# Reordering around the tensor engine in a four-layer image network: search, clips and convolutions in the sampling stage, statistics and expansion in the branch stage

## The diff under test

In the sampling stage, `farthest` goes from the end of the image before into chunk 1 of the image itself, `reaches` from chunk 1 to 2, and `clip` of the next image three instructions or so earlier in chunk 3. On TensorE the convolution in chunk 1 goes one row later, and the wait for the buffer of a convolution is split between its two banks; on ScalarE `middle` of chunk 3 goes ahead of `conv_input`. Some first loads of the stages go ahead of the weights. The z1 pass gets four input buffers instead of two, its statistics stay in an on-chip tile (no store, no load), and the coefficients are read from where they are computed. In the second pass two chunks of image m + 2 (not m + 1) are expanded behind the second half of image m.

```diff
@@ -704,6 +704,21 @@
 
         @block.sync
         def _(sp):
+            def image(m):
+                return A["x1"].rearrange("i (e c) t -> (i e) c t", c=C)[bass.ds(m, 1)].rearrange("m c t -> (m c) t")[:, 0:H * FR]
+
+            def image_ahead(m):
+                flat = ahead[:].rearrange("p y x -> p (y x)")
+                for h in range(2):
+                    at = (1 - h) * FR
+                    sp.dma_start(flat[h * C:(h + 1) * C, at:at + H * FR], image(m)).then_inc(s_ah, 16)
+
+            def coefficients_ahead(m):
+                sp.dma_start(aheadc[:], cfs[:, bass.ds(m, 1), :].rearrange("p m k -> p (m k)")).then_inc(s_ah, 16)
+
+            for h in range(2):
+                sp.dma_start(mvs[h * C:(h + 1) * C], A["mv1"].rearrange("i (e c) k -> c (i e) k", c=C)).then_inc(s_w, 16)
+            image_ahead(0)
             for dst, src in ((ident, A["c_ident"]), (avg, A["c_avg"]), (dif, A["c_dif"]), (wc, A["w_c"]), (bc, A["b_c"]), (col_lo, A["c_col_lo"]),
                              (col_hi, A["c_col_hi"])):
                 sp.dma_start(dst[:], src).then_inc(s_w, 16)
...
             def load_raw(m):
                 for h in range(2):
                     at = (MG - HR * h) * FR
                     sp.dma_start(raw[h * C:(h + 1) * C, at:at + H * FR], image(m)).then_inc(s_raw, 16)
                 sp.dma_start(rawc[:], cfs[:, bass.ds(m, 1), :].rearrange("p m k -> p (m k)")).then_inc(s_raw, 16)
 
+            sp.wait_ge(s_cf, 1)
+            coefficients_ahead(0)
             sp.wait_ge(s_zero, 1)
-            sp.wait_ge(s_cf, 1)
-            load_ahead(0)
             load_raw(0)
             sp.wait_ge(s_xd, 1)
-            load_ahead(1)
+            image_ahead(1)
+            coefficients_ahead(1)
 
             def body(i, first, last):
                 for p in range(2):
                     m = 2 * i + p
                     if not last:
                         sp.wait_ge(s_xd, m + 2)
-                        load_ahead(m + 2)
+                        image_ahead(m + 2)
+                        coefficients_ahead(m + 2)
                     sp.wait_ge(s_x2, m + 1)
                     for h in range(2):
                         dst = A["x2"][bass.ds(m, 1)].rearrange("m c h t -> (m c) h t")[:, h, :]
@@ -769,8 +773,8 @@
                 if first:
                     if q == 0:
                         pe.wait_ge(s_xc, m + 1)
-                    wait(pe, s_off, 2 * (CH * m + q))
                     for k in range(2):
+                        wait(pe, s_off, 2 * (CH * m + q) - 1 + k)
                         y = 2 * RC * q + RC * k
                         for x in range(3):
                             pe.matmul(banks[k], wc[:, x, :], xc[:, y:y + RC, x:x + W], start=(x == 0), stop=False)
@@ -847,13 +851,13 @@
                                 pe.wait_ge(s_row, 4 * N + r - 2)
                             pe.wait_ge(s_prod, 5 * N + r + 1)
                             row_sum(c, r, terms[:, (5 * c + r) % 4], None if r == 0 else dy[:, RC * c + r - 1:RC * c + r - 1 + RC, :])
-                            if r == 1 and c == 1:
+                            if r == 1 and c == 2:
                                 pe.wait_ge(s_read, m + 1)
                             if r == 1 and not start:
                                 finish(CH * m if c else CH * m - CH, c - 1 if c else 3)
-                            if follows and c in (1, 2) and r in (1, 3):
-                                convolve(*ahead_of, first=(r == 1), second=(r == 3))
-                            if r == 4 and c == 0:
+                            if follows and c in (1, 2) and r in (3 - c, 5 - c):
+                                convolve(*ahead_of, first=(r == 3 - c), second=(r == 5 - c))
+                            if r == 4 and c == 1:
                                 spread_far(m)
@@ -953,9 +957,9 @@
                     shares(m, p, 3)
                     if follows:
                         offsets(m + 1, 1 - p, 3)
+                    middle(N + 3, p, 3)
                     if not last:
                         conv_input(m + 2)
-                    middle(N + 3, p, 3)
                     if follows:
                         shares(m + 1, 1 - p, 0)
 
@@ -1157,7 +1161,6 @@
                 dve.bn_aggr(mv2[:, p, :], st6[:].rearrange("p a b -> p (a b)")).then_inc(s_x2, 1)
 
             clip(0, 0)
-            farthest(0, 0)
 
             def stored(i, p, first):
 
@@ -1177,25 +1180,25 @@
                         products(m, p, c, 0)
                         if not (start and c == 0):
                             weigh(N4, before, 2)
-                        if c == 1:
+                        if c == 2:
                             reaches(m, p)
                         products(m, p, c, 1)
                         if not (start and c == 0):
                             weigh(N4, before, 3)
                         products(m, p, c, 2)
+                        if c == 1:
+                            farthest(m, p)
+                        if c == CH - 1 and not (last and p == 1):
+                            clip(m + 1, 1 - p)
                         products(m, p, c, 3)
                         weigh(CH * m, c, 0)
                         products(m, p, c, 4)
                         weigh(CH * m, c, 1)
-                        if c == CH - 1 and not (last and p == 1):
-                            clip(m + 1, 1 - p)
                         if c > 0:
                             output(m, p, c - 1, stored(i, p, first))
                         elif not start:
                             output(m - 1, 1 - p, 3, None)
                             complete(m - 1, 1 - p)
@@ -1211,6 +1214,7 @@
     RB = 7
     CH, LB = HR // RB, RB * W
     HS = HR * W
+    NX = 4
     with ExitStack() as ctx:
         def sb(name, shape, dt=F32):
             return ctx.enter_context(nc.sbuf_tensor("br_" + name, shape, dt))
...
@@ -1283,47 +1285,33 @@
 
         @block.sync
         def _(sp):
+                for h in range(2):
+                    sp.dma_start(x2[C * h:C * h + C, k, :], src[:, h, :]).then_inc(s, 16)
...
             for dst, src in ((ident, A["c_ident"]), (avg4, A["c_avg4"]), (dif4, A["c_dif4"]), 
                              (w1, A["w_1"]), (w2, A["w_2"]), (gb, A["gb12"])):
                 sp.dma_start(dst[:], src).then_inc(s_w, 16)
-            sp.dma_start(mvs[:], A["mv2"].rearrange("m p k -> p m k")).then_inc(s_w, 16)
-
-            def load(m, p, s):
-                src = A["x2"][bass.ds(m, 1)].rearrange("m c h t -> (m c) h t")
-                for h in range(2):
-                    sp.dma_start(x2[C * h:C * h + C, p, :], src[:, h, :]).then_inc(s[p], 16)
-                sp.dma_start(coef[:, p, :], cfs[:, bass.ds(m, 1), :].rearrange("p m k -> p (m k)")).then_inc(s[p], 16)
-
-            sp.wait_ge(s_zero, 1)
-            sp.wait_ge(s_cf, 1)
-
-            for p in range(2):
-                load(p, p, s_x2)
-
-            def body(i, first, last):
-                for p in range(2):
-                    m = 2 * i + p
-                    if not last:
-                        sp.wait_ge(s_xn, m + 1)
-                        load(m + 2, p, s_x2)
-                    sp.wait_ge(s_st1, 2 * CH * (m + 1))
-                    sp.dma_start(A["z1st"][bass.ds(m, 1)].rearrange("m p k -> (m p) k"), st[:, p, :]).then_inc(s_sto[p], 16)
-
-            pairs(sp, body)
-            for p in range(2):
-                sp.wait_ge(s_sto[p], 16 * NP)
-            sp.dma_start(z1st[:], A["z1st"].rearrange("m p k -> p m k")).then_inc(s_all, 16)
+            for m in range(2, min(NX, B)):
+                load(m, m, s_x2[m])
+            for m in range(NX, B):
+                sp.wait_ge(s_xn, m - NX + 1)
+                load(m, m % NX, s_x2[m % NX])
 
             sp.wait_ge(s_xn, B)
             for p in range(2):
-                load(p, p, s_x2b)
+                load(p, p, s_x2b[p])
 
             def body2(i, first, last):
                 for p in range(2):
                     m = 2 * i + p
                     if not last:
                         sp.wait_ge(s_xnb, m + 1)
-                        load(m + 2, p, s_x2b)
+                        load(m + 2, p, s_x2b[p])
 
                     sp.wait_ge(s_z2b, 2 * (m + 1))
                     for c in range(CH):
@@ -1379,6 +1367,8 @@
 
             for c in range(CH):
                 expand(0, 0, c)
+            for c in range(2):
+                expand(1, 1, c)
 
             for m in range(B):
                 p = m % 2
@@ -1396,66 +1386,66 @@
                                                a1[32 * j:32 * j + 32, p, HR * h + RB * c + y:HR * h + RB * (c + 1) + y, x:x + W],
                                                start=(tap == 0), stop=(tap == 8))
                     mm.then_inc(s_cv, 1)
-                    if m + 1 < B:
-                        for c in (2 * h, 2 * h + 1):
-                            expand(m + 1, 1 - p, c)
```

(132 more changed lines are left out.)

1 line of the change is left out of this document (removed).

## The computation

```python
x = x + attention(_gn(x), ...)                       # 7 x 7 shifted windows, 8 heads
x = x + deform_sample(_gn(x), L1_conv_kernel, L1_conv_bias)
x = x + branches(_gn(x), W1, gamma1, beta1, W2, gamma2, beta2, W3, gamma3, beta3)
x = x + quantise(_gn(x), L3_conv_embeddings)         # nearest of 256 codes

# deform_sample: a 3x3 convolution gives 2 offsets for each pixel and channel
offsets = lax.conv_general_dilated(x, kernel, (1, 1), 'SAME', ...) + bias
coords = offs + grid
c0 = jnp.clip(coords[..., 0], 0.0, w - 1)
c1 = jnp.clip(coords[..., 1], 0.0, h - 1)
lt = jnp.floor(coords); rb = jnp.ceil(coords); frac = coords - lt
vals_t = vals_lt + (vals_rt - vals_lt) * frac[..., 0]
vals_b = vals_lb + (vals_rb - vals_lb) * frac[..., 0]
mapped = vals_t + (vals_b - vals_t) * frac[..., 1]

# branches: 1x1 convolution to 32 x 4 channels (z1), a batch norm over all images
# (mean and variance of z1), relu (a1), 3x3 convolutions from 4 channels of each
# branch (z2), a second batch norm over all images, relu, a third product and norm
```

## Baseline

| what | value |
|---|---|
| time of the kernel before, median | 7026.99 us |
| the profiled execution's own time | 7043.08 us |
| its span in the profile | 7041.2 us |
| busy share of the span: PE, DVE, ACT, POOL | 81%, 70%, 50%, 38% |
| sampling, stretch 2400 to 4500 us: PE, DVE, ACT busy | 1852.17, 1511.08, 1219.37 us, granted clock 0.95 |
| z1 statistics, stretch 4850 to 4900 us: PE, DVE, ACT busy | 34.57, 37.05, 16.12 us, clock 0.83, DMA share 0.68, 149 GB/s |
| expansion and convolution, 5100 to 5400 us: PE, DVE, ACT busy | 270.23, 78.68, 90.16 us, clock 0.97 |

### Its profile

How to read it: one execution, slowest core, us unless ns; L and a number is a source line. 1 busy time by engine, 2 the same in 40 slices (tenths; PEclk the granted TensorE clock), 3 DMA queues, 4 the chain that set the end, 5 groups by cost and what they waited for, 6 DMA issues and landing times. The chain is left out here.

```text
span 7041.2 us, 228521 instructions
## 1 busy us (share of the span) xinstructions
PE 5688.9 (81%) x97635; PEld 3883.8 (55%) x97635; DVE 4946.3 (70%) x8246; ACT 3542.8 (50%) x5144; POOL 2689.6 (38%) x1572
## 2 busy tenths in 40 slices
PE   6888888888885888888888888885798868666665
PEld 4665666666663666666666666663455546333332
DVE  7888888788884777767777777776322236788887
ACT  5777777777774655555555555552222323111111
POOL 4766666666673121212121112110000000577777
PEclk9999999999998999999999999997899989666666
DMA  1101011011001232232223322326455555445544
GB/s 33 29 24 31 22 32 31 22 32 30 22 23 44 51 58 50 50 65 58 50 50 63 61 50 50 60 44 134 102 112 112 111 149 201 124 123 136 131 123 98
DMA packets 397908, 491.10 MB, mean 70 GB/s; under 512 B 313584, under 2 KB 349680, under 8 KB 378480
## 3 DMA queue, kind: packets, MB, share of 16 engines
q1 hardware_dynamic: 371312, 451.02, 27.7%
q0 software_dynamic: 25600, 25.74, 1.7%
HBM read 343.59 MB, written 132.90 MB: 68 GB/s over the span
## 5 line engine op out<-in xcount | busy, mean ns | idle before, releaser
L1886 POOL DMA_INDIRECT qu_code<-in_emb_t,qu_index x800 | 754.2, 943 | 1575.4 <-DVE qu_index L2012 1395.6
L1069 DVE TENSOR_TENSOR df_terms<-df_dxy,df_wt 128x1568 f32<-128x1568 f32 x512 | 994.7, 1963 | 0.0
L455 POOL TENSOR_TENSOR at_shifted<-at_score,at_smax 128x1568 f32<-128x1568 f32 x256 | 722.0, 2820 | 666.6 <-DVE at_smax L533 664.0
L975 POOL TENSOR_TENSOR df_dy<-df_xd 128x600 f32<-128x600 f32 x64 | 138.7, 2167 | 2044.6 <-PE df_ps L791 1998.5
L300 PE MATMUL at_psR<-at_ident,at_prob 128*128 128x128 f32 x4096 | 587.2, 291 | 276.1 <-POOL at_prob L460 119.0
L776 PE MATMUL df_ps<-df_xc,df_wc 128*128 128x392 f32 x1536 | 620.2, 559 | 175.3 <-ACT df_u L906 148.6
L460 POOL TENSOR_TENSOR at_prob<-at_prob,at_rsum 128x1568 f32<-128x1568 f32 x256 | 732.7, 2862 | 1.1 <-DVE at_rsum L541 1.1
L790 PE MATMUL df_ps<-df_terms,df_minus 64*64 64x196 f32 x5120 | 565.2, 336 | 152.7 <-DVE df_rows L1078 123.7
L300 PEld LDWEIGHTS at_psR<-at_ident,at_prob 128*128 128x128 f32 x4096 | 470.9, 147 | 355.2 <-ACT at_on L397 108.0
L1078 DVE TENSOR_TENSOR df_rows<-df_ps,df_wt 128x392 f32<-128x392 f32 x512 | 287.3, 561 | 485.5 <-PE df_ps L791 485.4
L890 ACT ACTIVATE df_u<-df_ps,df_bc 64x84 f32<-64x84 f32 (+3 forms) x768 | 259.8, 338 | 684.3 <-PE df_ps L782 534.5
(11 more groups left out here) (261 smaller groups left out, 13362.3 us busy)
## 6 DMA issues: line engine op xcount, KB each, us to landing
qu_z<-z SPq DMA_DIRECT2D x64, 1568.0 KB, 6.6
df_ahead<-x SPq DMA_DIRECT2D x64, 826.0 KB, 16.1
df_raw<-x SPq DMA_DIRECT2D x64, 826.0 KB, 12.0
br_x<-x SPq DMA_DIRECT2D x128, 392.0 KB, 5.1
z<-br_z SPq DMA_DIRECT2D x256, 196.0 KB
x<-at_frame SPq DMA_DIRECT2D x16, 1740.5 KB
at_xtok<-in_x SPq DMA_DIRECT2D x32, 784.0 KB, 7.9
x<-df_x2o SPq DMA_DIRECT2D x64, 392.0 KB, 4.0
```

What stands on the lines that cost most here:

```text
L455: nc.gpsimd.tensor_tensor(shifted[:], score[:, n % 2], smax[:, n % 2].unsqueeze(2).to_broadcast([P, 32, TOK]), ALU.subtract).then_inc(s_su ...
L1069: dve.tensor_tensor(terms[:, (5 * c + j) % 4].rearrange("p t (y x) -> p t y x", x=W), taps, wt[:, c % 2, 1].rearrange("p t (y x) -> p t y ...
L1886: pool.indirect_dma_start(out=code[0:rows, p, n, :], out_offset=None, in_=A["emb_t"], in_offset=bass.IndirectOffsetOnAxis(ap=index[0:rows, ...
```

## Expected

TensorE was taken to bound sampling and the second branch pass. Gains of 112 + 35 + 8 + 20 + 30 us made 205 us, less 20 for replacement waits: 6842 us predicted, range 6765 to 6940.

## Timing with the edit

Run time went down by 0.87%.

The changed kernel took 6975.61 us (median of 4 runs, 6962.1 to 6977.83), beside 7030.76 us for the kernel before in the same comparison (4 runs). The ratio is 0.9913, interval 0.989 to 0.9935: 55 us were won, where 185 were forecast, and the time lies outside the range.

What follows compares the result with a forecast made beforehand.

Steps and rivals of the forecast that it cites:

- TensorE bounds both stages, and only waits that end last for it are worth anything: Sampling and second branch pass: TensorE busy 1852.17 of 2100 us and 270.23 of 300 us, so only its idle rest is winnable.
- Sampling wins 112 us, since VectorE starts an image 3.4 us earlier and a split wait gives one more: Sampling: VectorE's start of an image moves some 3.4 us forward, the split wait gives about one more; 112 us won.
- The size of the 112 us: Sampling: 3.5 of the 4.5 us an image counted as won, times 32, giving 112 us.
- the two named waits of TensorE: Sampling: TensorE's waits for ScalarE's offsets, 125.9 us over 27 images, and for VectorE's weighed rows, 96.3 us.
- TensorE's wait for the offsets shrinks, since the search is a cause of it: Sampling, image start: the search of 3.40 us is a cause of VectorE's lateness, behind the offsets wait of 125.9 us.
- The z1 pass wins 35 us, its statistics on chip 8: Branch stage, z1 pass: falls from some 165 to about 130 us; statistics kept on chip save a wait of 8.0 us.
- Earlier expansion wins 30 us: Second branch pass: expanding earlier removes TensorE's 36.4 us of waiting for a1, and perhaps little more; counted as 30 us.
- Earlier loads at three stage starts win 20 us: The three stage starts: earlier loads save about 20 us.
- 20 us taken off for waits that take the place of those removed: Whole sum: 20 us deducted from the 205 us for waits that replace those removed.
- The strongest way to end slower: search and clips, 4.4 us, stand in TensorE's way: Sampling, chunks 1 and 3: search and clips stand between products TensorE wants, 32 times 4.4 us, about 7070 us; slower 0.03.

## Looking back

### Why the prediction was wrong

The change made the kernel 55 us faster, 7030.76 to 6975.61 us; 6842 us, 185 less, had been forecast. The main cause of the gap is one small piece of the reordering. After the search for an image's farthest offset, TensorE spreads its result by a small product, and VectorE reads it with six instructions of about 1 us in all. The reading was put into chunk 2 of the image ahead of the products that TensorE wants next, while the spreading stands at the end of chunk 1. At that border TensorE is the one behind, so VectorE could no longer run ahead of it: VectorE stood 3.83 us for TensorE, then TensorE stood 2.13 us for VectorE, and in part of the images TensorE's granted clock fell behind that, to 0.66 over 4 us in the one looked at. With the reading two products later, and TensorE's final sum one row later, the kernel took 6870.06 us, 106 us less (98 by the ratios to the kernel before); with the sum alone later it took 6977.49 us, nothing less.

- *TensorE bounds both stages, and only waits that end last for it are worth anything.* Right. It was busy 88% of sampling before and 89% after, and each experiment that took away one of its waits won time.
- *Sampling wins 112 us, since VectorE starts an image 3.4 us earlier and a split wait gives one more.* This is the step that failed. The stage took 2401.2 us before and 2401.7 us after for 31 images. What was left out is the new wait that the reading's place made. The search was looked at for its own length, 3.40 us, and it did fit where VectorE had idled; its consumer on VectorE was not followed to its new place. One chunk earlier, in the kernel before, the same reading had never waited, since VectorE was late there and the spreading had begun 4.5 us and more ahead of it in the image looked at. Moving the search and its reading in this way alone in the kernel before made it 98 us slower; putting them back alone in the changed kernel made that 79 us faster (6897.08 us; 63 by the ratios). So the other sampling changes were worth 72 us in the stage, and the move cost them.
- *The size of the 112 us.* With the reading placed later, sampling took 103 us less. That this is near 112 is in part luck, as only one of the two named waits of TensorE gave anything. Its wait for VectorE's rows fell from 3.6 to 1.8 us an image. The other 1.5 us of the 3.3 won in an image are a wait of 0.9 us for ScalarE, which the forecast did not name and which the change removed, and, by an estimate from TensorE's busy time, some 0.6 us less time for the same work, at a granted clock of 0.96 for 0.95.
- *TensorE's wait for the offsets shrinks, since the search is a cause of it.* It did not: 128.1 us over 27 images, against 125.9, and still 4.7 us an image with the reading placed later. It did shrink, to 3.3 us an image, when the search was put back at the end of the image before, so moving the search away did not help it. Relieved of the search, VectorE waits at the start of an image for ScalarE's weights, 3.4 us in the image looked at. A large part of the wait for the offsets hangs on 3.6 us in which VectorE executes nothing, when it reads two flags and branches at the completion of the image before. Without those the wait fell to 32.8 us over 29 images and the kernel to 6757.96 us. That was in the profile before (107.4 us of idle ahead of the completion, over 32 images) and not read.
- *The z1 pass wins 35 us, its statistics on chip 8.* Right, 42.4 and 7.9 us. VectorE's wait fell from 49.8 to 4.1 us, and the pass went at VectorE's own pace, 121.3 us for 256 operations that had been busy 124 us of 164. TensorE's granted clock rose from 0.83 to 0.99 there. Which part of the change did it is not shown: the four input buffers, the coefficients no longer loaded for each image (ScalarE's 110.5 us of waiting ended with that load) and the statistics no longer stored came together.
- *Earlier expansion wins 30 us.* It won 2.6, which is nothing beside a scatter of 18 us in the same pass. TensorE's 36.4 us of waiting for a1 did go, but the expansion half an image earlier also wants its input half an image earlier, while the load for it is issued at the same point as before, with only two buffers in that pass. ScalarE came to wait 193.9 us for loads and TensorE 24.6 us for ScalarE. With four buffers the pass took 679.7 us, 18 to 36 us less than with two: the size of the term was about right once the load kept pace.
- *Earlier loads at three stage starts win 20 us.* They won 10 at the start of sampling and none at the other two (25.3 and 25.7 us from the last completion to the first normalised input; 38.2 and 41.1 us from the last convolution to the first normalisation of the last stage), where what is waited for is not the load put first.
- *20 us taken off for waits that take the place of those removed.* Too little: the new wait of the reading alone took some 100 us, and the waits for loads in the second branch pass took most of what the earlier expansion was to win.
- *The strongest way to end slower: search and clips, 4.4 us, stand in TensorE's way.* The right kind of cost, with the wrong instruction. The long search cost nothing on balance: in chunk 1, with the reading placed later, sampling was 31 us shorter than with the search back at its old place. The short reading behind it cost 3.3 us an image.

The Trainium skill, "TensorE: Matmul & The Clock Gate", section "HAM oscillation — how this bites in real kernels", describes a loop in which the wait of each round sends the clock back to half rate, so that it costs its length and a slow stretch behind it. The changed kernel's trace agrees for the wait for the offsets: 4.65 us of wait, then a granted clock of 0.57 in the 8 us around the convolution behind it, and the like in three other images looked at.

What stays open: whether the reads of the flags or the branch make up VectorE's 3.6 us, since both were left out together. The Trainium skill, "Runtime: NRT & Kernel Launch", section "Instruction fetch mechanics", says that a taken branch out of the prefetched window stalls for a fetch; no run here shows how much of the 3.6 us that would be.

### What to carry to other kernels

When a chain of small steps crosses engines (search, spread, read), move it as a chain: look at where each step's consumer now stands and which engine is behind there, and leave work for the other engine between a step and the engine's next use of its result. When a stage is to run further ahead, its loads have to be issued further ahead too. And a wait removed at one point of a repeating round of work over several engines is worth its length only if no other wait of the round grew, so count the time between two instances of the same instruction, not the waits.

### What the runs showed of the hardware

- The granted clock fell behind a short wait in some images and not in others. In the changed kernel it was 0.66 over 4 us behind 2.13 us of waiting. Without the flag reads it was 0.65 over 4 us behind the same wait in one image, but 1.00 in every stretch of 4 us from 2800 to 3036 us, over three images. Behind the waits for the offsets of some 4.65 us it fell in every image looked at (0.50 to 0.57 in the lowest stretch), behind 1.13 us it stayed at 1.00.
- VectorE's idle time of 3.6 us around two flag reads and a branch cost 6.4 us an image; leaving it out made the kernel 218 us faster (207 by the ratios). Nearly half of it is, by the estimate from one image (2.9 us), the slower clock of the convolution behind it.
- In the z1 pass the granted clock rose from 0.83 to 0.99 when VectorE alone set the pace: TensorE is busy 117 of 122 us there, with the same work that it did in 113 of 164 us before. The clock of a stage thus changed with the order of the work around it.
